# Reordering VectorE, ScalarE, GpSimd and the transfer queue inside one slot of a fused scan-attention and spiking-FFN kernel

### What is the reference?

```python
# x: [8, 1024, 256]; sa, ca, ga, sb, cb, gb: per-batch shift, scale and gain rows
h = layernorm(x) * (1 + ca) + sa
q, v = (h @ Wq.T), (h @ Wv.T)
state = decay_scan(v, decay)                     # s[t] = decay * s[t-1] + v[t]
y = layernorm(q * state) * ln_gamma + ln_beta
x = x + ga * ((y * silu(h @ Wg.T)) @ Wo.T)
m = layernorm(x) * (1 + cb) + sb
drive = square(relu(m @ W_fc.T)) @ W_proj.T      # 1024 hidden features
# 5 steps: mem = 0.9*mem + drive - (mem > 1); spike = mem > 1
x = x + gb * (spikes.sum() / 5)
```

### What was edited?

Only orders change; no operation is added or removed. On VectorE the first scan, z_lo, the second scan and y come ahead of threshold 1 (the second pass); threshold 3, threshold 4 and the scaling of the count come ahead of m by token; and y is normalised ahead of h_lo, not behind it. On GpSimd chunk 3's low part comes ahead of m's deviation, and chunk 5's behind y's deviation. On ScalarE the gate comes ahead of m's lower halves. In the transfer queue y's statistics go out ahead of m's transposed read.

```diff
# transfer queue
+                if live(s, A) and not goes_back("y", s):
+                    statistics_out("y", s + A)
                 if live(s, B) and not goes_back("m", s):
                     m_to_channels(s + B)
...
                 if live(s, A) and not goes_back("y", s):
-                    statistics_out("y", s + A)
                     statistics_in("y", s + A)
# GpSimd
                 if live(s, 0):
                     low(s, 2)
+                    low(s, 3)
                 if live(s, B):
                     inverse_std("m", s + B)
...
                 if live(s, 0):
-                    for k in range(3, EARLY):
-                        low(s, k)
+                    low(s, 4)
                 if live(s, A):
                     inverse_std("y", s + A)
+                if live(s, 0):
+                    low(s, 5)
# ScalarE
+                if live(s, A):
+                    gating(s)
                 if live(s, B) and not goes_back("m", s):
                     m_to_halves(s)
-                if live(s, A):
-                    gating(s)
# VectorE
                 if live(s, E):
                     spike_pass(s, 0)
-                if last_z:
-                    z_low(s)
                 if live(s, B) and not last_z:
                     gated(s)
-                if live(s, E):
-                    spike_pass(s, 1)
...
                 if live(s, A) and not starts(s):
                     scan(s, p, [0])
-                if live(s, B) and not last_z:
+                if live(s, B):
                     z_low(s)
...
                 if live(s, E):
+                    spike_pass(s, 1)
                     spike_pass(s, 2)
-                    spike_pass(s, 3)
                 if live(s, B):
                     attn_residual(s, p)
                     stats_of("m", s, p)
                     stats_settled("m", s)
                     moments_of("m")
                 if live(s, E):
+                    spike_pass(s, 3)
                     spike_pass(s, 4)
+                    scale_count(s)
                 if live(s, B):
                     normalise_m(s, p)
-                if live(s, E):
-                    scale_count(s)
...
+                if live(s, A) and goes_back("y", s):
+                    normalise_by_token("y", s, p)
                 if live(s, B):
                     m_low(s, p)
+                if s % 2 == 0 and live(s, A):
+                    wo_low(s // 2 + 1)
+                if live(s, A) and not goes_back("y", s):
+                    normalise("y", s, p)
                 if live(s, X):
                     h_low(s)
-                if s % 2 == 0 and live(s, A):
-                    wo_low(s // 2 + 1)
-                if live(s, A) and goes_back("y", s):
-                    normalise_by_token("y", s, p)
-                if live(s, A) and not goes_back("y", s):
-                    normalise("y", s, p)
```

### What did one profiled run look like?

How to read it: one execution, slowest core, us unless ns; L and a number is a source line. 1 busy time by engine, 2 the same in 40 slices (tenths; PEclk the granted TensorE clock), 3 DMA queues, 4 the chain that set the end, 5 groups by cost and what they waited for, 6 DMA issues and landing times.

```text
span 617.1 us, 9209 instructions
## 1 busy us (share of the span) xinstructions
PE 581.6 (94%) x3409; PEld 504.3 (82%) x3409; DVE 496.2 (80%) x869; ACT 411.4 (67%) x585; POOL 309.0 (50%) x262
## 2 busy tenths in 40 slices
PE   8987989999999999999999998999999999969996
PEld 7765878888888798888888887898978888868876
DVE  5688589799896979879797978979698997846567
ACT  4444948767785877678586867868577677645560
POOL 2664824737263474726356471636547262432445
PEclk8999999999999999999999999999999999979998
DMA  8412554646645464464645475363645463020102
GB/s 346 169 75 103 144 110 160 165 141 171 183 126 145 158 176 151 125 206 125 155 162 140 170 142 201 110 189 119 165 172 132 141 163 112 27 76 2 44 1 69
DMA packets 104653, 84.37 MB, mean 137 GB/s; under 512 B 66192, under 2 KB 91808, under 8 KB 104352
## 3 DMA queue, kind: packets, MB, share of 16 engines
q1 hardware_dynamic: 104320, 82.98, 46.0%
q10 hardware_dynamic: 288, 0.79, 0.3%
HBM read 46.94 MB, written 22.67 MB: 113 GB/s over the span
## 4 chain that ended last, share of the span: by engine, by line
DVE 40%; DMA 20%; ACT 14%; PE 12%; POOL 6%; issue 6%; SPq 1%; DVEq 0%; POOLq 0%; ACTq 0%
DMA m<-m_planes 9%; DMA m_planes<-by_token 8%; DVE spikes L938 5%; DVE state L946 5%; DVE z_lo L990 4%; ACT m L697 3%; DVE m_tok L925 3%; ACT h L716 3%; PE fc_ps L1203 3%; PE pair L1250 3%; DVE stats_m L869 3%; DVE spikes L935 3%; DVE h_lo L995 3%; DVE y L889 3%; ACT h_hi L726 2%
## 5 line engine op out<-in xcount | busy, mean ns | idle before, releaser
L497 POOL TENSOR_TENSOR sq_lo<-hidden_f,sq_hi 128x512 fp32r<-128x512 f32 x97 | 130.8, 1363 | 187.4 <-ACT sq_hi L667 185.5
L1250 PE MATMUL drive<-proj_hi,sq_hi 128*128 128x256 f32 x480 | 137.7, 287 | 9.9 <-DVE sq_lo L1019 9.8
L1250 PE MATMUL drive<-proj_lo,sq_hi 128*128 128x256 f32 x480 | 135.4, 282 | 0.0
L1250 PE MATMUL drive<-proj_hi,sq_lo 128*128 128x256 f32 x480 | 135.3, 282 | 0.0
L1203 PE MATMUL fc_ps<-m_hi,fc_hi 128*128 128x512 f32 x256 | 101.9, 398 | 0.9 <-ACT hidden_f L653 0.5
L1250 PEld LDWEIGHTS drive<-proj_hi,sq_hi 128*128 128x128 f32 x480 | 91.1, 190 | 13.9 <-DVE sq_lo L1019 12.7
L1203 PE MATMUL fc_ps<-m_hi,fc_lo 128*128 128x512 f32 x256 | 101.1, 395 | 0.0
L1250 PEld LDWEIGHTS drive<-proj_lo,sq_hi 128*128 128x128 f32 x480 | 91.2, 190 | 0.6
L1250 PEld LDWEIGHTS drive<-proj_hi,sq_lo 128*128 128x128 f32 x480 | 91.1, 190 | 0.0
L653 ACT ACTIVATE hidden_f<-fc_ps 128x512 f32<-128x512 f32 x128 | 74.7, 584 | 22.7 <-PE fc_ps L1203 22.6
L667 ACT ACTIVATE sq_hi<-hidden_f 128x512 fp32r<-128x512 f32 x128 | 80.7, 630 | 4.0 <-DVE hidden_f L1014 0.5
(11 more groups left out here) (146 smaller groups left out, 1183.7 us busy)
## 6 DMA issues: line engine op xcount, KB each, us to landing
xt<-x_tok SPq DMA_DIRECT2D x16, 512.0 KB, 5.4
xr<-x_tok SPq DMA_DIRECT2D x16, 512.0 KB, 7.1
out_tok<-x SPq DMA_DIRECT2D x15, 512.0 KB, 4.8
h<-x_ch SPq DMA_DIRECT2D x14, 512.0 KB, 6.2
rows_x<-stat_rows_x SPq DMA_DIRECT2D x14, 512.0 KB, 4.4
m_planes<-by_token SPq DMA_DIRECT2D x14, 512.0 KB, 3.2
y_planes<-by_token SPq DMA_DIRECT2D x13, 512.0 KB, 2.8
rows_y<-stat_rows_y SPq DMA_DIRECT2D x13, 512.0 KB, 4.3
```

The costliest lines, as they stand in the source:

```text
L497: nc.gpsimd.tensor_tensor(sq_lo[:, k, :], sq[:, k % SQ, :], sq_hi[:, k, :].bitcast(F32), ALU.subtract).then_inc(sq_lo_ready, 1)
L1250: last = nc.tensor.matmul(out[:, c * D:(c + 1) * D], x[:, c * P:(c + 1) * P], w, start=start and i == 0, stop=stop and i == len(weights) - 1)
```

### How fast was the old version?

| what | before |
|---|---|
| median of 3 runs (range) | 618.68 us (617.14 to 620.76) |
| profiled execution: own time, span | 619.36 us, 617.1 us |
| granted TensorE clock, mean | 0.986 |
| TensorE busy | 581.6 us, 94% |
| VectorE busy | 496.2 us, 80% |
| ScalarE busy | 411.4 us, 67% |
| GpSimd busy | 309.0 us, 50% |
| chain that ended last, by engine | DVE 40%, DMA 20%, ACT 14%, PE 12%, POOL 6%, issue 6% |
| its two largest lines | DMA m<-m_planes 9%, DMA m_planes<-by_token 8% |

### What was expected?

The prediction took a ring through m's transfers and VectorE, not TensorE, to bound the kernel. It summed 618.7 + 9 for the ring + 2 near the end, rounded down to 628.5 us, 8 times in 10 between 619 and 637.

### Did it help?

The edit cost 2.7% of the run time.

The changed kernel took 635.08 us (median of 4, 631.03 to 640.11) against 618.55 us; the ratio is 1.0268, with a 95% interval of 1.0188 to 1.0348. It is slower by 16.5 us, where 10 were forecast.

What follows compares the result with a forecast made beforehand.

Steps and rivals of the forecast that it cites:

- 0.7 us longer: Net growth forecast for the ring in each slot, over 13 slots some 9 us.
- A ring (each slot's m, through memory and VectorE, releases the next slot) sets the pace, and not TensorE: A slot of about 36 us is a ring from residual through m's transfers and VectorE to the next first threshold.
- 1.3 us comes back: VectorE from m_lo's start to the scaling's end: 6.1 us, with 1.28 us idle before h_lo, becomes 4.8 us packed.
- m by token 1.95 us later, with the residual "where it was": VectorE: two more 1.2 us operations, less a 0.28 us wait, delay m_tok by 1.95 us; early pass order leaves residual unmoved.
- 0.1 us for the queue: Allowance for GpSimd's work after m's upper half and the transfer queue holding m's way back until y's statistics leave.
- Chunk 5's low part stalls the projection by near 3 us a slot: GpSimd: ready at about 259.3 instead of 256.55, behind chunk 4 and y's deviation; mostly overlaps the later m.
- z_lo's waits disappear and are worth nothing by themselves: TensorE's waits for z_lo, 3.0 us in a 250 us stretch, go, but are slack when the ring is VectorE's.
- 2 us more near the end: Added for chunk 5's projection stall in the slot before the last two, where nothing hides it.

### Why the direction came right and the sum did not

The time was forecast at 628.5 us, slower, and 635.1 us was measured. The measured loss comes of two of the moves together. First, in even slots VectorE now makes the output weights' low part ahead of y and h_lo, and it waits 1.8 us there for a copy that ScalarE makes only after h_hi; the forecast did not have this. Second, y's statistics now stand in the transfer queue ahead of m's transposed read, and the read came 1.4 us later to its use; the forecast had allowed 0.1 us. With the weights' part alone put behind h_lo the kernel took 615.0 us, with the statistics alone put behind the read 618.0 us, with both 616.9 us, and 635.1 us with neither. Undoing either one removes the whole loss.

That the direction came right is in part luck. With the weights' part behind h_lo the packed order works as the forecast assumed, and the kernel is a little faster than before (ratio 0.992, 0.989 to 0.995): its slots measured 35.69 us against 35.65 us before, where the forecast had them 0.7 us longer, and the end is faster. With the weights' part where the change puts it they measured 37.64 us. Of these 2.0 us more than before, m by token gives 1.2, the read 1.4, a shorter way from m by token to the read -0.3, and VectorE's queue from m_lo on -0.35. The steps in turn:

- **A ring (each slot's m, through memory and VectorE, releases the next slot) sets the pace, and not TensorE: right in the main.** With h_lo put back directly behind m_lo TensorE no longer waited for it, but VectorE's queue from m_lo on took 6.39 us instead of 5.02 with the weights' part last. m_lo started at nearly the same time in both, and the slot was 37.20 us instead of 35.69 (630.9 us against 615.0). TensorE's wait for a late h_lo reached the ring only through the following residual (next step).
- **"1.3 us comes back" by packing y between m_lo and h_lo: this step failed.** It was read from an odd slot. There it held: 6.06 us from m_lo to the next first pass became 4.69 us. In even slots the packed order has the weights' low part at its head; 6.66 us became 7.18 us where 5.29 us was to be had. The late h_lo also made the following odd slot's residual late, 11.2 us into the slot against 9.55 us with the weights' part moved. The queue after m_lo (1.03 us) and the later m_lo (0.92 us) together are 1.95 us a slot, 21 us over 11 slots.
- **m by token 1.95 us later, with the residual "where it was": the first part near, the second wrong.** From the residual to m by token it took 2.1 us more (6.62 against 4.48 us, even slots), as three operations instead of one stand there. But the residual came 1.7 us earlier: threshold pass 3 had left the stretch ahead of it, and z_lo took 1.2 us instead of 1.9. So m by token came only 0.5 us later in even slots (16.18 against 15.68 us). The 2.1 us of odd slots (17.81 against 15.74) came of the late h_lo: with the weights' part moved it was 16.17 us there too. Putting threshold 4 and the scaling back behind m did not shorten the slot (37.65 us).
- **0.1 us for the queue: mis-sized.** The order in the queue let y's statistics go first, and the transposed read behind them took 5.95 us from issue to use instead of 4.52, means of 11 slots. That is 1.4 us a slot. It nearly cancels what packing y gave: with only the weights' part moved, m_lo starts 1.42 us later than before, 1.27 us of it in the read, and the rest is 1.38 us shorter. The moves on ScalarE and in GpSimd's list did not hold m up: the write of its planes was issued 2.88 us after m by token, against 2.92 before.
- **Chunk 5's low part stalls the projection by near 3 us a slot: wrong.** TensorE waited 8.9 us in 15 slots for low parts from GpSimd, 0.6 us each, and as long ahead of the projection as before in all (10.1 against 9.9 us). The whole projection had moved later with its slot, and y's deviation took 1.2 us, not 2.0. With h_lo put back directly behind m_lo, where TensorE did not stand for h_lo, that wait was 23.5 us, 1.6 us each.
- **z_lo's waits disappear and are worth nothing by themselves: right.** They are gone from the profile of the changed kernel (5.1 us in all before), and its slots are longer all the same.
- **2 us more near the end: wrong in sign.** The forecast passed over y's normalisation by token, which the change puts ahead of m_lo. It matters in one slot, the one that took 40.75 us, where TensorE had stood 6.0 us for it, as VectorE was waiting 4.77 us for m_hi first. That slot fell from 40.75 to 33.99 us. The kernel before with this move alone took 611.8 us against 619.6.

The steps that were too small (the weights' wait, the read) and the gain that was missed (7 us at the end) partly cancelled, so the total came out nearer than its terms. That undoing both moves gains no more than undoing one has its reason in y's statistics: sent behind the read, they come back late, and with h_lo behind y VectorE waits 16.8 us in all for y's rows. What h_lo back ahead of y together with the old queue order would give was not tried.

### What carries over to other kernels?

Before an operation is moved to the head of an in-order queue, look up what each operation that moves with it waits for, in every kind of slot: one of 0.7 us whose input came 1.8 us later held two others and, with the rest of this change, cost 20 us. Undo suspected moves singly and together: each of the two here looked like the whole cause (20 and 17 us), and both together gave 18 us. Price a reordering on the sum that closes the ring (here m_lo's start plus VectorE's queue after it), and not on the engine that shows the waits; a wait taken from TensorE alone came back as another. Look at the few slots that run another path as well: the largest gain lay in one of them.

### What did the runs show of the hardware?

The write of y's statistics issued just ahead of a transposed read slowed the read. In the changed kernel these 4 KB were issued 0.5 to 0.9 us ahead of it. The read's issue took 2.9 us and it landed after 5.5 us; with the write behind it 1.9 and 4.2 us (medians of 14). In two slots the issue took only 1.6 and 1.7 us with the write ahead, and the data were still used 5.2 and 6.9 us after it, so the longer issue alone does not explain the late landing. Whether the size or the form of the write matters was not varied. The one read in the ring without such a write ahead of it, near the end of the changed kernel, was used 4.24 us after its issue.

VectorE and GpSimd held each other up. Before, z_lo started within a chunk that GpSimd had begun:

```profile
274.25 1.30 POOL L497 TENSOR_TENSOR sq_lo<-hidden_f,sq_hi 128x512 fp32r<-128x512 f32 x1 [11.52 <-ACT sq_hi L667]
...
274.75 1.89 DVE L990 TENSOR_TENSOR z_lo<-y,z_hi 128x1024 fp32r<-128x1024 f32 x1
```

After, z_lo was there first:

```profile
246.22 1.22 DVE L993 TENSOR_TENSOR z_lo<-y,z_hi 128x1024 fp32r<-128x1024 f32 x1
...
246.78 3.11 POOL L498 TENSOR_TENSOR sq_lo<-hidden_f,sq_hi 128x512 fp32r<-128x512 f32 x2 [13.29 <-ACT sq_hi L670]
```

The one that came second paid: z_lo 1.89 us instead of 1.22, or GpSimd's two chunks 3.11 us instead of twice 1.30. z_lo's end at 276.64 us is 1.09 us behind the chunk's end at 275.55, near one undisturbed z_lo (1.22 us). The Trainium skill, "SBUF — State Buffer", section "Who interferes with whom", says that a VectorE instruction with two SBUF inputs contends with a GpSimd instruction that reads SBUF, through a port pair that is an exclusive lock, and that the order of issue decides which of the two blocks; these rows agree, with z_lo paying 0.67 us when it came second and nothing when it came first.
